# A factorization-machine layer in split float32: the loads of the first step spread over three queues, and one warm-up matmul fewer

## The chip, the cores and the metric

The kernel runs on one core of one Trainium2 chip. The metric is the device time of one execution in microseconds, taken as the median of several runs. Beside it there is one profiled execution, whose trace lists the instructions of each engine and the packets of the DMA queues. Times in the trace count from the span's start.

## The reference, cut to what matters

All arrays are float32. There are 1024 samples of 2048 features, and 512 outputs.

```python
sum_emb = sae_features @ emb                               # (1024, 2048) @ (2048, 512)
sum_sq  = sae_features * sae_features @ (emb * emb)
interaction = 0.5 * (sum_emb * sum_emb - sum_sq)
h = jax.nn.relu(interaction @ mlp1_w.T + mlp1_b)
interaction_out = h @ mlp2_w.T + mlp2_b
linear_out = sae_features @ linear_w.T + linear_b
return linear_out + interaction_out
```

## The kernel before, in words

The host transposes and tiles the arrays: `xT`, `emb` and `linT` are each 16 tiles of 128 features (128 partitions). The large products are computed by a seven-product scheme on halves of the operands. Their first phase has seven products of four steps each, 28 steps (`SL_STEPS`). A step takes two tiles of features. It multiplies a stationary block of 128 x 512 per tile, half embeddings (columns 0 to 255) and half linear weights (columns 256 to 511), with a moving block of 512 samples. The squares' product follows in 28 smaller steps (`Q_STEPS`), then the two small layers.

Each operand is split in two: a leading part (`..._hi`, a rounded cast, made by ScalarE, or by VectorE for the first samples) and the rest (`..._lo`, a subtraction on VectorE). One product of a block is then three matmuls, hi x hi, hi x lo and lo x hi. Four blocks of 128 outputs (`d`) and two tiles (`t`) give 24 matmuls per step.

Step 0 has an order of its own, since its data are the first to arrive. It uses feature tiles 8 and 9 (`t` = 0 and 1) and samples 0 to 511. Its six transfers have a semaphore each:

- `x0_loaded[0]` and `x0_loaded[1]`: samples of tiles 8 and 9, 256 KB each
- `e0_loaded` and `e1_loaded`: embeddings of tiles 8 and 9, 128 KB each
- `l0_loaded` and `l1_loaded`: linear weights of tiles 8 and 9, 128 KB each

TensorE first runs `WARM_UPS` matmuls of a tile of zeros (lines 438 to 440) into a bank that is overwritten later. Then it takes the embeddings of tile 8 without a split, in plain float32, as soon as `x0_loaded[0]` and `e0_loaded` have come (lines 446 to 450); each of these two matmuls shows as two pieces in the trace. Then come three groups of six matmuls (lines 451 to 467): tile 8 with the linear weights, tile 9 with the embeddings, tile 9 with the linear weights. The casts of the three weight blocks are on ScalarE (lines 769 to 774), each behind the wait for its transfer, in that order. VectorE's order (lines 1027 to 1033) is: cast and rest of the samples of tile 8, cast of the samples of tile 9, rest of the weights of the first and the second group, rest of the samples of tile 9, rest of the weights of the third group. Engines run their instructions in order, so VectorE's rest for the first group stands behind the cast of tile 9's samples and its wait.

Before the change SyncE issues the samples of tile 8, the linear weights of tile 8 and the embeddings of tile 9 (lines 326 to 328), and behind them the loads of step 1 (lines 330 to 333) and of all later steps. ScalarE issues the embeddings of tile 8, the samples of tile 9 and the linear weights of tile 9 (lines 766 to 768) and then loads its function table. GpSimd issues only additions within memory by DMA (lines 383 to 407), late in the kernel; before the first of these it has nothing to do.

Of the kernel before, what the change touches and what calls it, by code (L numbers as in the profile page):

```python
# [21 lines left out]
A12, A21, A11, A22 = range(4)  # L22
# [37 lines left out]
def build(nc, xT, emb, linT, w1T, w2T, bias, outT):  # L60
# [3 lines left out]
    NB = 512  # L64
    H = B // NB
    BANKS = DT * H
    NH = D // 2
    assert BANKS == 8 and H == 2 and KT == 16 and DT == 4
    RESULTS = [(j, 0, NB) for j in (4, 5, 6, 7, 0, 1, 2)] + [(3, 0, NB // 2), (3, NB // 2, NB)]
    WARM_UPS = 7  # L70
    KB = 1024

    with ExitStack() as ctx:
        def sem(name):
            return ctx.enter_context(nc.semaphore(name))
# [9 lines left out]
        def at(name, shape, kb, dt=F32):  # L85
            return nc.alloc_sbuf_tensor_at(name, shape, dt, offset=base + kb * KB)
# [6 lines left out]
        x = at("x", [P, 32, NB], X_AT)  # L93
        sig = at("sig", [P, 8, NB], SIG_AT)
        w_raw = [at(f"w_raw{op}", [P, RING * 2, NB], WRAW_AT + 12 * op) for op in range(2)]
# [40 lines left out]
        x0_loaded = [sem(f"x0_loaded{t}") for t in range(2)]  # L136
        e0_loaded = sem("e0_loaded")
        l0_loaded = sem("l0_loaded")
        e1_loaded = sem("e1_loaded")
        l1_loaded = sem("l1_loaded")  # L140
# [133 lines left out]
        def f_half(f, h):  # L274
            return f[:, 4 * h:4 * h + 4, :]
# [10 lines left out]
        @block.sync  # L286
        def _(sp):
            def load_x(q, j):
                kh, bh = X_HALVES[q]
                k = kh * 8 + 2 * j  # L290
                sp.dma_start(x_part(q, j), xT[k:k + 2, :, bh * NB:(bh + 1) * NB].rearrange("a p n -> p a n")
                             ).then_inc(x_loaded[q][j], 16)

            def load_w(n):
                if n >= RING + 2:
                    sp.wait_ge(w_lo_ready, n - RING)
                elif n == RING + 1:
                    sp.wait_ge(w1_halves_lo, 2)
                elif n == RING:
                    sp.wait_ge(w0_lo_ready, 3)  # L300
                    sp.wait_ge(e0_used, 1)
                i, j = divmod(n, STEPS)
                for op, (kh, nh) in enumerate(W_BLOCKS[i]):
                    k = kh * 8 + 2 * j
                    for src, c0 in ((emb, 0), (linT, NH)):
                        sp.dma_start(w_part(n, op)[:, :, c0:c0 + NH],
                                     src[k:k + 2, :, nh * NH:(nh + 1) * NH].rearrange("a p n -> p a n")
                                     ).then_inc(w_loaded[n % RING], 16)

            def load_again(q, j, loaded):  # L310

                sp.wait_ge(x_lo_ready, {A12: PD, A11: PF}[q] * STEPS + j)
                kh, bh = X_HALVES[q]
                k = kh * 8 + 2 * j
                sp.dma_start(x_part(q, j), xT[k:k + 2, :, bh * NB:(bh + 1) * NB].rearrange("a p n -> p a n")
                             ).then_inc(loaded[j], 16)

            def load_f(f, b):
                kh, nh = divmod(b, 2)
                for h in range(2):  # L320
                    k = kh * 8 + 4 * h
                    sp.dma_start(f_half(f, h), emb[k:k + 4, :, nh * NH:(nh + 1) * NH].rearrange("a p n -> p a n")
                                 ).then_inc(f_loaded[b][h], 16)


            sp.dma_start(x[:, A12 * 8, :], xT[8, :, 0:NB]).then_inc(x0_loaded[0], 16)
            sp.dma_start(w_raw[0][:, 0, NH:], linT[8, :, 0:NH]).then_inc(l0_loaded, 16)
            sp.dma_start(w_raw[0][:, 1, 0:NH], emb[9, :, 0:NH]).then_inc(e1_loaded, 16)

            for t in range(2):  # L330
                sp.dma_start(x[:, A12 * 8 + 2 + t, :], xT[10 + t, :, 0:NB]).then_inc(x1_loaded[t], 16)
                for src, c0 in ((emb, 0), (linT, NH)):
                    sp.dma_start(w_raw[0][:, 2 + t, c0:c0 + NH], src[10 + t, :, 0:NH]).then_inc(w1_landed[t], 16)
            for n in range(2, SL_STEPS):
                i, j = divmod(n, STEPS)
                if i == PB:
                    load_x(A12, j)
                if i == PA:
                    load_x(A11, j)
                load_w(n)  # L340
                if n == 3:
                    sp.dma_start(b_sb[:], bias).then_inc(b_loaded, 16)

                if 4 <= n < 10:
                    load_x((A21, A22)[n % 2], (n - 4) // 2)
                if n == 10:
                    load_x(A21, 3)
                    load_x(A22, 3)

                if 19 <= n < 19 + STEPS:  # L350
                    load_again(A12, n - 19, r12_loaded)
                if 23 <= n < 23 + STEPS:
                    load_again(A11, n - 23, r11_loaded)
                if n == 25:
                    sp.wait_ge(w_combined, w_combinings(PF * STEPS + STEPS - 1))
                    load_f(f11, 0)
                if n == 26:
                    sp.wait_ge(w_combined, w_combinings(PG * STEPS + 1))
                    load_f(f21, 2)
            sp.wait_ge(w_combined, w_combinings(PG * STEPS + 3))  # L360
            load_f(f12, 1)
            sp.wait_ge(w_lo_ready, SL_STEPS - 1)
            load_f(f22, 3)

            sp.wait_ge(qx_lo_ready, (QE + 1) * STEPS)
            for j in range(STEPS):
                sp.wait_ge(z4_summed[j], 16)
            sp.dma_start(w1_raw[:], w1T.rearrange("t p n -> p t n")).then_inc(w1_loaded, 16)
            sp.dma_start(w2_raw[:], w2T.rearrange("t p n -> p t n")).then_inc(w2_loaded, 16)

            for n, (j, c0, c1) in enumerate(RESULTS):
                h, o = divmod(j, DT)
                sp.wait_ge(y_ready, n + 1)
                sp.dma_start(outT[o, :, h * NB + c0:h * NB + c1], lin[:, j, c0:c1]).then_inc(stored, 16)
            sp.wait_ge(stored, 16 * len(RESULTS))

        @block.gpsimd
        def _(gp):

            def sum_z1(j):  # L380
                gp.wait_ge(z1_begun, j + 1)
                gp.wait_ge(r_squared[A22], j + 1)
                gp.dma_start(sig_part(j), x_part(A22, j), accum_op=ALU.add).then_inc(z1_summed[j], 16)

            def sum_z3(j):
                gp.wait_ge(r_squared[A21], j + 1)
                gp.wait_ge(r_squared[A11], j + 1)
                gp.dma_start(x_part(A21, j), x_part(A11, j), accum_op=ALU.add).then_inc(z3_summed[j], 16)

            def sum_z2(j):  # L390

                gp.wait_ge(z1_summed[j], 16)
                gp.wait_ge(z3_summed[j], 16)
                gp.wait_ge(qx_lo_ready, j + 1)
                gp.dma_start(x_part(A11, j), sig_part(j), accum_op=ALU.add).then_inc(z2_summed[j], 16)

            def sum_z4(j):

                gp.wait_ge(z2_summed[j], 16)
                gp.wait_ge(qx_lo_ready, STEPS + j + 1)  # L400
                gp.dma_start(x_part(A12, j), x_part(A11, j), accum_op=ALU.add).then_inc(z4_summed[j], 16)

            def sum_t4(h):

                gp.wait_ge(t2_ready, h + 1)
                gp.wait_ge(qw_lo_ready, 2 * QB + h + 1)
                gp.dma_start(f_half(f21, h), f_half(f11, h), accum_op=ALU.add).then_inc(t4_summed[h], 16)

            for j in range(3):
                sum_z3(j)  # L410
            sum_z1(0)
            sum_z1(1)
            sum_z3(3)
            sum_z2(0)
            sum_z1(2)
            sum_z2(1)
            sum_z1(3)
            sum_z2(2)
            sum_z2(3)
            sum_z4(0)  # L420
            sum_z4(1)
            sum_t4(0)
            sum_z4(2)
            sum_z4(3)
            sum_t4(1)

        @block.tensor
        def _(pe):
# [9 lines left out]
            pe.wait_ge(zeros_ready, 1)  # L438
            for _ in range(WARM_UPS):
                nc.tensor.matmul(psum[:, BANKS - 1, :], zeros[:, 0:P], zeros[:], start=True, stop=True)  # L440
# [182 lines left out]
        def _(eng):  # L623
# [140 lines left out]
                nc.scalar.copy(qm_hi[m % Q_RING][:], q_source(m)).then_inc(qx_hi_ready, 1)  # L764

            eng.dma_start(w_raw[0][:, 0, 0:NH], emb[8, :, 0:NH]).then_inc(e0_loaded, 16)
            eng.dma_start(x[:, A12 * 8 + 1, :], xT[9, :, 0:NB]).then_inc(x0_loaded[1], 16)
            eng.dma_start(w_raw[0][:, 1, NH:], linT[9, :, 0:NH]).then_inc(l1_loaded, 16)
            eng.wait_ge(l0_loaded, 16)
            nc.scalar.copy(sta_hi[0][:, 0, NH:], w_raw[0][:, 0, NH:]).then_inc(w0_hi_ready, 1)  # L770
            eng.wait_ge(e1_loaded, 16)
# [402 lines left out]
```

## Time and profile before

| what | value |
|---|---|
| median of 3 runs | 279.33 us |
| the three runs | 279.15, 279.33, 280.28 us |
| profiled execution | 279.17 us |
| its span, first to last instruction | 277.4 us |
| TensorE busy | 273.4 us (99%) |
| VectorE busy | 211.9 us (76%) |
| ScalarE busy | 161.5 us (58%) |
| GpSimd busy | 16.0 us (6%) |
| DMA, mean over the span | 178 GB/s |

PE is TensorE, PEld its weight loads, DVE VectorE, ACT ScalarE, POOL GpSimd, SP SyncE; a name with q behind it is the part of the engine that issues DMAs. The busy time of PE is modelled from the starts of matmuls, so that waits in its stream are seen better in the weight loads. Of the rows below, those of a timeline give the start, the length, the engine, the line, the operation, the tile written and the tile read, and in brackets how long the engine had been idle and what ended that.

### The profile page before, as it was taken

The page shows a single profiled execution, that of the slowest core. Times are in us where ns is not written, and L with a number is a line of the kernel's source. Part 1 is how long each engine was busy: PE and PEld are TensorE (multiplying, and loading weights), DVE is VectorE, ACT ScalarE, POOL GpSimd, SP SyncE. Part 2 cuts the span into 40 slices and gives each one's busy share as a digit, 9 for nine tenths or more (in the row PEclk, how much of TensorE's full clock was granted, in tenths as well). Part 3 has the DMA queues.
Part 4 walks back from the last instruction along what each step waited for, and adds up shares of the span by engine and source line. Part 5 has one row for each costly group of instructions (what it writes and reads, how often), then busy time and mean ns, then how long its engine had stood idle before and what let it go on. Part 6 is the DMA issues. An engine that isn't in the chain of part 4 may idle for free.

```text
span 277.4 us, 3244 instructions
## 1 busy us (share of the span) xinstructions
PE 273.4 (99%) x1205; PEld 223.9 (81%) x1205; DVE 211.9 (76%) x214; ACT 161.5 (58%) x180; POOL 16.0 (6%) x22
## 2 busy tenths in 40 slices
PE   8999999999999999999999999999999999999995
PEld 3888888888888888888888888888888888888885
DVE  3865378999977686994960699989979999789253
ACT  2556532554454447757975997596496553789100
POOL 0000000000000000000123314600000000000000
PEclk9999999999999999999999999999999999999999
DMA  6999989724244898679799999999500000000034
GB/s 195 375 368 374 363 298 285 245 76 150 81 151 152 249 288 284 209 192 364 206 247 255 211 211 184 192 203 206 216 1 0 2 0 0 2 0 0 0 141 164
DMA packets 35535, 49.50 MB, mean 178 GB/s; under 512 B 2368, under 2 KB 25152, under 8 KB 35520
## 3 DMA queue, kind: packets, MB, share of 16 engines
q1 hardware_dynamic: 32496, 39.34, 43.2%
q0 software_dynamic: 2592, 9.44, 17.8%
q10 hardware_dynamic: 432, 0.52, 0.7%
q8 instruction: 10, 0.16, 0.2%
q14 instruction: 5, 0.04, 0.0%
HBM read 37.75 MB, written 2.10 MB: 144 GB/s over the span
## 4 chain that ended last, share of the span: by engine, by line
PE 99%; DVE 0%; issue 0%
PE psum L430 90%; PE psum L569 8%; PE psum L440 1%; DVE lin L1140 0%; DVE zeros L1011 0%
## 5 line engine op out<-in xcount | busy, mean ns | idle before, releaser
L430 PE MATMUL psum<-mov_hi,sta_hi 128*128 128x512 f32 x222 | 85.0, 389 | 0.0
L430 PE MATMUL psum<-mov_hi,sta_lo 128*128 128x512 f32 x222 | 84.9, 389 | 0.0
L430 PE MATMUL psum<-mov_lo,sta_hi 128*128 128x512 f32 x222 | 84.9, 389 | 0.0
L430 PEld LDWEIGHTS psum<-mov_hi,sta_hi 128*128 128x128 f32 x222 | 41.6, 188 | 9.4 <-issue 0.7
L430 PEld LDWEIGHTS psum<-mov_lo,sta_hi 128*128 128x128 f32 x222 | 41.6, 188 | 8.8
L430 PEld LDWEIGHTS psum<-mov_hi,sta_lo 128*128 128x128 f32 x222 | 41.6, 188 | 8.6 <-DVE sta_lo L1024 0.2
L430 PE MATMUL psum<-qm_hi,qs_hi 128*128 128x512 f32 x112 | 43.6, 389 | 0.0
L430 PE MATMUL psum<-qm_lo,qs_hi 128*128 128x512 f32 x112 | 43.6, 389 | 0.0
L430 PE MATMUL psum<-qm_hi,qs_lo 128*128 128x512 f32 x112 | 43.6, 389 | 0.0
L635 ACT CAST sta_hi<-w_raw 128x1024 fp32r<-128x1024 f32 x18 | 19.0, 1055 | 30.9 <-PE psum L430 22.9
L907 DVE TENSOR_TENSOR sta_lo<-w_raw,sta_hi 128x1024 fp32r<-128x1024 f32 x18 | 22.0, 1224 | 16.1 <-ACT sta_hi L635 16.1
L938 DVE TENSOR_TENSOR qm_lo<-x,qm_hi 128x1024 fp32r<-128x1024 f32 x24 | 29.1, 1221 | 3.0 <-ACT qm_hi L764 3.0
L764 ACT CAST qm_hi<-x 128x1024 fp32r<-128x1024 f32 x24 | 24.6, 1045 | 0.0
L430 PEld LDWEIGHTS psum<-qm_hi,qs_hi 128*128 128x128 f32 x112 | 21.0, 188 | 4.4
L430 PEld LDWEIGHTS psum<-qm_lo,qs_hi 128*128 128x128 f32 x112 | 21.0, 188 | 4.4
L430 PEld LDWEIGHTS psum<-qm_hi,qs_lo 128*128 128x128 f32 x112 | 21.0, 188 | 4.3
L912 DVE TENSOR_TENSOR mov_lo<-x,mov_hi 128x1024 fp32r<-128x1024 f32 x18 | 22.0, 1220 | 0.6 <-ACT mov_hi L780 0.6
L635 ACT CAST sta_hi<-tau 128x1024 fp32r<-128x1024 f32 x8 | 8.4, 1055 | 22.1 <-PE psum L430 15.3
L934 DVE TENSOR_TENSOR qs_lo<-f,qs_hi 128x1024 fp32r<-128x1024 f32 x8 | 9.8, 1225 | 11.2 <-ACT qs_hi L753 11.2
L642 ACT CAST mov_hi<-x 128x1024 fp32r<-128x1024 f32 x17 | 17.8, 1050 | 0.0
L683 ACT ACTIVATE x<-x 128x1024 f32<-128x1024 f32 x16 | 16.1, 1051 | 0.0
L753 ACT CAST qs_hi<-f 128x1024 fp32r<-128x1024 f32 x8 | 8.4, 1056 | 13.1 <-PE psum L430 13.1
(96 smaller groups left out, 346.2 us busy)
## 6 DMA issues: line engine op xcount, KB each, us to landing
x<-xT SPq DMA_DIRECT2D x22, 512.0 KB, 7.4
w_raw<-emb SPq DMA_DIRECT2D x34, 256.0 KB, 4.3
w_raw<-linT SPq DMA_DIRECT2D x34, 256.0 KB, 5.2
f<-emb SPq DMA_DIRECT2D x8, 512.0 KB, 7.8
x<-x POOLq DMA_DIRECT2D x8, 512.0 KB, 9.0
sig<-x POOLq DMA_DIRECT2D x4, 512.0 KB, 9.2
x<-sig POOLq DMA_DIRECT2D x4, 512.0 KB, 7.1
outT<-lin SPq DMA_DIRECT2D x7, 256.0 KB, 2.1
```

What stands on the lines that cost most here:

```text
L430: return nc.tensor.matmul(psum[:, bank, :], sta[:, st, d * P:(d + 1) * P], mov[:, mt, :], start=start, stop=stop, skip_group_check=skip)
L440: nc.tensor.matmul(psum[:, BANKS - 1, :], zeros[:, 0:P], zeros[:], start=True, stop=True)
L569: return nc.tensor.matmul(psum[:, bank, c0:c1], w[:, t, o * P:(o + 1) * P], m[h][:, t, c0:c1], start=start, stop=stop, skip_group_check=True)
L635: nc.scalar.copy(sta_hi[n % RING][:], w_source(n)).then_inc(w_hi_ready, 2 if n == 2 else 1)
L642: nc.scalar.copy(mov_hi[n % RING][:], x_source(n)).then_inc(x_hi_ready, 1)
L683: nc.scalar.activation(x_part(q, j), x_part(q, j), ACT.Square).then_inc(r_squared[q], 1)
L753: nc.scalar.copy(qs_hi[p % 2][:], f_source(p)).then_inc(qw_hi_ready, 1)
L764: nc.scalar.copy(qm_hi[m % Q_RING][:], q_source(m)).then_inc(qx_hi_ready, 1)
L907: nc.vector.tensor_tensor(sta_lo[n % RING][:], source, sta_hi[n % RING][:].bitcast(F32), ALU.subtract).then_inc(w_lo_ready, 2 if n == 2 el ...
L912: nc.vector.tensor_tensor(mov_lo[n % RING][:], source, mov_hi[n % RING][:].bitcast(F32), ALU.subtract).then_inc(x_lo_ready, 2 if n == 2 el ...
L934: nc.vector.tensor_tensor(qs_lo[p % 2][:], f_source(p), hi, ALU.subtract).then_inc(qw_lo_ready, 1)
L938: nc.vector.tensor_tensor(qm_lo[m % Q_RING][:], q_source(m), qm_hi[m % Q_RING][:].bitcast(F32), ALU.subtract).then_inc(qx_lo_ready, 1)
```

## The change

Of the six transfers of step 0, the two of the linear weights go to GpSimd's queue, ahead of its additions. SyncE issues the samples of both tiles and then the loads of step 1 as before; ScalarE issues the embeddings of both tiles. `WARM_UPS` is 6 instead of 7. All waits, casts and products stay as they are.

```diff
-    WARM_UPS = 7
+    WARM_UPS = 6
...
             sp.dma_start(x[:, A12 * 8, :], xT[8, :, 0:NB]).then_inc(x0_loaded[0], 16)
-            sp.dma_start(w_raw[0][:, 0, NH:], linT[8, :, 0:NH]).then_inc(l0_loaded, 16)
-            sp.dma_start(w_raw[0][:, 1, 0:NH], emb[9, :, 0:NH]).then_inc(e1_loaded, 16)
+            sp.dma_start(x[:, A12 * 8 + 1, :], xT[9, :, 0:NB]).then_inc(x0_loaded[1], 16)
...
+            gp.dma_start(w_raw[0][:, 0, NH:], linT[8, :, 0:NH]).then_inc(l0_loaded, 16)
+            gp.dma_start(w_raw[0][:, 1, NH:], linT[9, :, 0:NH]).then_inc(l1_loaded, 16)
 
             for j in range(3):
                 sum_z3(j)
...
             eng.dma_start(w_raw[0][:, 0, 0:NH], emb[8, :, 0:NH]).then_inc(e0_loaded, 16)
-            eng.dma_start(x[:, A12 * 8 + 1, :], xT[9, :, 0:NB]).then_inc(x0_loaded[1], 16)
-            eng.dma_start(w_raw[0][:, 1, NH:], linT[9, :, 0:NH]).then_inc(l1_loaded, 16)
+            eng.dma_start(w_raw[0][:, 1, 0:NH], emb[9, :, 0:NH]).then_inc(e1_loaded, 16)
             eng.wait_ge(l0_loaded, 16)
```

## Rows read from the trace of the kernel before

**Rows 1.** The page: span, busy time of TensorE, granted clock in 40 slices.
```profile
span 277.4 us, 3244 instructions
PE 273.4 (99%) x1205; PEld 223.9 (81%) x1205; DVE 211.9 (76%) x214; ACT 161.5 (58%) x180; POOL 16.0 (6%) x22
PEclk9999999999999999999999999999999999999999
```

**Rows 2.** The chain that ended last, in order of time: start, us, what.
```profile
0.86 0.28 DVE zeros L1011
...
1.19 3.12 PE psum L440 x7
4.31 248.28 PE psum L430 x1090
252.60 21.98 PE psum L569 x108
```

**Rows 3.** Timeline of TensorE's opening: weight loads, and two groups of step 1.
```profile
4.25 0.30 PEld L430 LDWEIGHTS psum<-x,w_raw 128*128 128x128 f32 x2 [0.80 <-DMA x<-xT]
...
4.79 0.19 PEld L430 LDWEIGHTS psum<-x,w_raw 128*128 128x128 f32 x1 [0.24 <-issue]
...
5.21 0.19 PEld L430 LDWEIGHTS psum<-x,w_raw 128*128 128x128 f32 x1 [0.24 <-issue]
...
6.10 0.30 PEld L430 LDWEIGHTS psum<-mov_hi,sta_hi 128*128 128x128 f32 x2 [0.69 <-issue]
...
7.03 0.30 PEld L430 LDWEIGHTS psum<-mov_hi,sta_lo 128*128 128x128 f32 x2 [0.17 <-DVE sta_lo L1024]
...
10.36 1.07 PE L430 MATMUL psum<-mov_hi,sta_hi 128*128 128x512 f32 x4
...
11.26 1.07 PE L430 MATMUL psum<-mov_hi,sta_lo 128*128 128x512 f32 x4
```

**Rows 4.** Timeline of ScalarE and VectorE in step 0.
```profile
5.58 0.41 ACT L770 CAST sta_hi<-w_raw 128x256 fp32r<-128x256 f32 x1 [2.16 <-DMA w_raw<-linT]
...
6.22 0.43 DVE L1015 CAST mov_hi<-x 128x512 fp32r<-128x512 f32 x1 [1.06 <-DMA x<-xT]
...
6.56 0.42 DVE L1024 TENSOR_TENSOR sta_lo<-w_raw,sta_hi 128x256 fp32r<-128x256 f32 x1
```

**Rows 5.** Issues in the timeline; then times to landing: ScalarE's two (KB, us), line 326.
```profile
0.73 0.40 ACTq L766 DMA_DIRECT2D w_raw<-emb  x1
0.74 0.38 SPq L326 DMA_DIRECT2D x<-xT  x1
...
1.16 0.46 ACTq L767 DMA_DIRECT2D x<-xT  x1
1.18 0.42 SPq L327 DMA_DIRECT2D w_raw<-linT  x1
...
x<-xT ACTq DMA_DIRECT2D x1, 256.0 KB, 5.0
w_raw<-emb ACTq DMA_DIRECT2D x1, 128.0 KB, 3.4
...
DMA to landing us min/median/max: 3.2/3.2/3.2
```

**Rows 6.** Stretches of the opening; the last columns are granted clock, DMA share, GB/s.
```profile
1.75:2.00 0.25, 0.25 (x2) 0.00 (x0) 0.00 (x0) 0.00 (x0) 0.00 (x0) 1.00 0.51 152
2.00:3.00 1.00, 1.00 (x4) 0.43 (x3) 0.00 (x0) 0.86 (x1) 0.00 (x0) 1.00 0.83 218
3.00:4.00 1.00, 1.00 (x4) 0.17 (x2) 0.00 (x0) 0.42 (x1) 0.00 (x0) 1.00 0.94 303
```

**Rows 7.** GpSimd's first DMA (timeline), a stretch behind it, landing of line 388.
```profile
135.67 1.00 POOL L388 DMA_DIRECT2D x<-x  x1 [135.23 <-ACT x L683]
...
137.00:137.25 0.25, 0.25 (x2) 0.21 (x2) 0.25 (x2) 0.25 (x1) 0.00 (x0) 1.00 0.17 33
...
DMA to landing us min/median/max: 5.0/8.0/11.3
```

## The prediction
> **What bounds the kernel now.** I read the page's busy shares first, then the chain of waits over the whole span. TensorE is busy 99% of 277.4 us [rows 1]. The chain is one unbroken run of matmuls: from 1.19 the zero matmuls, from 4.31 the kernel's own products for 248.28 us, from 252.60 the last layer for 21.98 us [rows 2]. No other engine appears in it between the first and the last matmul. So the end moves one for one with whatever delays or advances TensorE in the opening, and with nothing else the change touches: a load that is earlier or later but covered is worth zero.
>
> The change lies in the opening, so next I read the timeline of the first 11 us. The weight loads show where TensorE really waits, since the ends of matmuls are modelled. The first product's weights go in at 4.25, after 0.80 us of waiting for a DMA; the weight loads of its later pieces stand at 4.79 and 5.21, the next product's at 6.10 and one more, held by VectorE's sta_lo, at 7.03 [rows 3]. A group of four in the steady stream takes 11.26 - 10.36 = 0.90 us [rows 3], 0.226 us each.
>
> The opening's idle time follows. From the first product's start (4.28) to step 1's first (10.36) is 6.08 us. The work in it is four float32 pieces at 5.21 - 4.79 = 0.42 us (1.70 with rounding) and 18 products of step 0 at 0.226 (4.07), together 5.77. That leaves 0.31 us. About 0.11 of it is the first weight load before the first piece can run (4.25 to the 4.79 - 0.42 = 4.37 at which that piece must have begun); it stays. **So at most 0.20 us of stall can vanish behind the first product.** It is in two places. At 6.10 TensorE waits for ScalarE's cast of the linear weights of tile 8, which ran 5.58 to 5.99 after waiting 2.16 us for their DMA [rows 4]. At 7.03 it waits for the sta_lo that VectorE made at 6.56, and VectorE was late because in its order the cast of x tile 9 stands ahead, and that waited for its DMA until 6.22 [rows 4].
>
> **The change part by part.**
>
> *One zero matmul fewer.* Seven take 1.19 to 4.31; at 512 columns in 3.12/7, about 0.43 us each (the last one's drain included), they run at the 1.2 GHz level, although the page prints a granted clock at full in every slice [rows 1, 2]; 0.226 us in the steady stream is the 2.4 GHz level. Six end near 3.88. The first product can't use that 0.43 us by itself: its data landed at 0.74 + 3.2 = 3.94 (x tile 8) and 0.73 + 3.4 = 4.13 (embeddings) [rows 5]. With unchanged landings it starts at 4.25 as before, and the matmul taken away leaves a hole instead of a gain. Worth: 0 at 4.13; up to -0.4 if both land by 3.75; nothing is lost but the cover for the clock (a rival below).
>
> *x tile 8 and the embeddings of tile 8 stay first in their queues, but a third queue joins them.* Issue times don't change (0.74, 0.73). In the DMA rows traffic begins in 1.75:2.00 and runs at 218 and then 303 GB/s with a busy share of 0.83 and 0.94 [rows 6], so there is little room for a third stream. Before, about 0.56 MB had moved by 4.00 (0.25 us at 152, one at 218, one at 303), of which the first pair is 0.39 MB: 0.17 MB belonged to transfers further back. If none of that stood in the way, the pair would be complete at about 3.4 and, with the 0.3 to 0.5 us from there to the landing, be there at 3.75: -0.4. If GpSimd's 128 KB is interleaved with the pair from its first packet on, up to 88 KB of it come ahead of the pair's last packets, 0.3 us at 303 GB/s; all 128 KB would be 0.42: +0.4. I take +0.15, nearer to the loaded end, as the share of 0.9 says that bandwidth and not issue is scarce.
>
> *Linear weights of tile 8 on GpSimd's queue.* The trace has no such load in the opening. GpSimd's nearest row is the one at 135.67, on a quiet chip: 1.00 us of issue work, first packets in 137.00:137.25, so about 1.5 us from issue to first packet [rows 7]; SyncE's and ScalarE's issue at 0.73 shows traffic from 1.75, so 1.0 us [rows 5, 6]. GpSimd is 0.5 us slower, and the 128 KB on ScalarE's queue took 3.4 [rows 5]: 3.9 after an issue at about 0.75 (if GpSimd starts with the other two, which its rows can't show), landing at 4.65, against 5.58 before [rows 4]. From below 3.4 (4.15). From above, 512 KB with an addition took 5.0 at best and 8.0 in the median [rows 7]: 5.75, 0.17 us later than before, and 8.75. The value taken is the one nearest to a quiet 128 KB. Landing at 4.65 puts the cast's end at about 5.1, in cover of the first product: the 6.10 wait goes.
>
> *Linear weights of tile 9 on GpSimd's queue.* At most 1.00 us behind the first, so about 5.65 by the same sum. Its products are the last six of step 0, which start 6 x 0.226 before 10.36, at 9.0: some 3 us of cover, even with the cast of 0.41. Worth 0. From above (5.0 and 8.0) 6.75 and 9.75; only the last would stall, by about 1.3.
>
> *x tile 9 second on SyncE's queue, the embeddings of tile 9 second on ScalarE's.* x tile 9 was issued at 1.16 and took 5.0; now it is issued at 1.18 [rows 5], behind 256 KB rather than 128 KB, but what goes with it is only this step's 1 MB. At 0.56 MB by 4.00 and 200 to 300 GB/s from there, 1 MB is through between 5.5 and 6.2: it lands 0.6 us earlier up to equally late. The embeddings move up a place. Then VectorE's sta_lo is ready by 6.95 at the latest, and TensorE, which starts 0.15 later, needs it at about 7.15: that stall goes too. If x tile 9 comes 0.5 later instead, the stall grows by about 0.35.
>
> *Queues passed.* SyncE issues one DMA fewer, so everything behind moves up by 1.18 - 0.74 = 0.44 us; ScalarE also one fewer, so its table load starts as much earlier. Both have cover: worth 0. On GpSimd the two loads stand ahead of accumulating DMAs whose waits release them at 135.67 [rows 7]: worth 0.
>
> The Trainium skill (DMA: Bandwidth & Descriptors, section "Issuing engines are not separate DMA queues") says that all issuing engines share the same sixteen DMA engines and that spreading issues saves issue time alone. The shares of 0.83 and 0.94 in [rows 6] agree. By that rule the gain would be only the earlier issue of tile 8's linear weights and of the embeddings, 0.4 us each, both under cover, and the result zero.
>
> **Sum.** +0.15 (first pair) - 0.20 (two stalls) = -0.05 us. The profiled execution took 279.17 us; 279.12. The median of the runs is 279.33, 0.16 above that execution, which would give 279.28. I predict 279.2: no change that can be measured.
>
> **Rivals.**
>
> *The gain comes in full.* The pair lands by 3.75, the matmuls of zeros end just ahead, both stalls go: -0.4 - 0.2, 278.6. For it: 0.17 MB of other traffic stood beside the pair. Against: that traffic is replaced, not removed, since this step's 1 MB is the same. Chance 0.12.
>
> *GpSimd's first load is late (slower).* Place: TensorE behind the first float32 product, waiting for the cast of tile 8's linear weights. It decides from a landing at 5.6 on; each microsecond beyond is a microsecond on the end. At 8.0 after issue it lands at 8.75: +3.2, 282.3; midway between 5.0 and 8.0, at 7.25: +1.7, 280.8. For it: GpSimd's medians. Against: those are four times the bytes, with an addition, beside other traffic. Chance 0.07. The Trainium skill (SBUF — State Buffer, section "SBUF: two separate sides") says that VectorE in some modes keeps GpSimd from writing its DMA descriptors; here only the fill of zeros at 0.86, 0.28 us long [rows 2], overlaps, so by that rule 4.65 becomes about 4.95, still under cover, and no run here shows such a wait.
>
> *TensorE's clock rises later (slower).* With six zero matmuls TensorE sits idle from about 3.9 to 4.25 or later, just where the pace now changes from 0.43 to 0.226 us. If the two float32 products (1.70 us of pieces) then run at the 1.2 GHz level, they take 1.7 us more: 280.8. For it: the hole comes exactly there. Against: TensorE is busy from 1.19 almost as long as before, and the hole is a few tenths. Chance 0.08.
>
> *Forecast:* 0.73.
>
> **How the numbers follow.** The forecast's own bounds are -0.6 and +0.6 (pair +0.4, x tile 9 +0.35, less what vanishes), 278.5 to 279.9 with the 0.16 between execution and median. The runs shown reach 280.28 for an unchanged kernel, and half of the clock rival lies below 280.6. Range 278.5 to 280.6. A measurement of this kernel can tell 0.5%, 1.4 us, from no change. Slower by more: most of the GpSimd case and the worse part of the clock case, 0.10. Faster by more would need TensorE to start before its data can arrive: 0.03. Within: 0.87.
>
> **What would show it.** Right: first product's weights at 4.2 to 4.6 after a hole in TensorE, no wait at the two later places, step 1's first product at 10.2 to 10.5, GpSimd's first load landed by 5. Wrong: ScalarE's first cast after 5.6, pieces of the float32 products at 0.85 us, or step 1 starting more than 1 us away from 10.36.

## The result, and the profile after

The changed kernel takes 280.24 us in the median of 12 runs (280.06 to 281.26), the kernel before 279.62 in 12 runs beside it (279.15 to 280.28): ratio 1.0029, 95% interval 1.0018 to 1.0039. It is a little slower, and the interval leaves out 1, where no change was forecast. The profiled execution took 281.26 us with a span of 279.5, the slowest of the twelve; 1.0 us of it is a second wait told below.

The page after, its span and its chain by engine [rows 1]:

```profile
span 279.5 us, 3242 instructions
PE 273.7 (98%) x1204; PEld 224.0 (80%) x1204; DVE 211.9 (76%) x214; ACT 161.4 (58%) x180; POOL 17.1 (6%) x24
...
PE 79%; DMA 11%; DVE 4%; SPq 4%; issue 1%; ACT 1%; DVEq 0%; ACTq 0%
```

TensorE's busy time is the same within 0.3 us, and the span is 2.1 longer: TensorE waits. The chain, 99% TensorE before, now runs through SyncE's issues and loads as far as 55.84, where that second wait ends, so in this trace it says nothing of the opening. The timeline of the opening does (the rows that answer to [rows 3, 4]; the last line is the time from issue to landing of the load of line 409, GpSimd's first):

```profile
1.26 0.71 POOL L409 DMA_DIRECT2D w_raw<-linT  x1 [0.82 <-POOLq L1170]
...
1.96 0.58 POOL L410 DMA_DIRECT2D w_raw<-linT  x1
...
3.86 0.43 DVE L1017 CAST mov_hi<-x 128x512 fp32r<-128x512 f32 x1 [2.73 <-DMA x<-xT]
...
4.12 0.50 PEld L433 LDWEIGHTS psum<-x,w_raw 128*128 128x128 f32 x2 [1.09 <-DMA x<-xT]
...
4.93 0.19 PEld L433 LDWEIGHTS psum<-x,w_raw 128*128 128x128 f32 x1 [0.32 <-issue]
...
5.36 0.19 PEld L433 LDWEIGHTS psum<-x,w_raw 128*128 128x128 f32 x1 [0.24 <-issue]
6.03 0.43 DVE L1017 CAST mov_hi<-x 128x512 fp32r<-128x512 f32 x1 [1.01 <-DMA x<-xT]
...
6.72 0.40 ACT L772 CAST sta_hi<-w_raw 128x256 fp32r<-128x256 f32 x1 [3.78 <-DMA w_raw<-linT]
...
7.27 0.70 PE L433 MATMUL psum<-mov_hi,sta_hi 128*128 128x512 f32 x2 [0.89 <-ACT sta_hi L772]
...
11.45 1.07 PE L433 MATMUL psum<-mov_hi,sta_hi 128*128 128x512 f32 x4
...
DMA to landing us min/median/max: 5.4/5.4/5.4
```

The linear weights of tile 8 land for the cast at 6.72 instead of 5.58. TensorE takes up their product at 7.27 instead of 6.13, and step 1 begins at 11.45 instead of 10.36. That 1.09 us is what the opening loses in this pair of traces. VectorE was idle for 2.73 us before 3.86, while both of GpSimd's issues ran (1.26 to 2.54), so VectorE didn't hold them up.

### The profile page after: what moved, and what is told of

The parts are those of the page before. It is cut to its first block, busy times and chain, and to the rows that moved or that the text cites. A ratio compares the mean times of both kernels' runs of the same rounds, so it can differ in the third digit from the quotient of the medians.

```text
span 279.5 us, 3242 instructions
## 1 busy us (share of the span) xinstructions
PE 273.7 (98%) x1204; PEld 224.0 (80%) x1204; DVE 211.9 (76%) x214; ACT 161.4 (58%) x180; POOL 17.1 (6%) x24
## 4 chain that ended last, share of the span: by engine, by line
PE 79%; DMA 11%; DVE 4%; SPq 4%; issue 1%; ACT 1%; DVEq 0%; ACTq 0%
PE psum L433 71%; DMA w_raw<-linT 11%; PE psum L572 8%; SPq L306 2%; DVE sta_lo L909 2%; DVE sig L877 1%; ACT sta_hi L638 1%; SPq L332 1%; DVE s L926 0%; DVE mov_lo L914 0%; SPq L330 0%; SPq L291 0%; DVE lin L926 0%; DVE lin L1142 0%; SPq L327 0%
```

## The experiments

Theory: GpSimd's first load lands late, and the end follows it. Rivals: the missing seventh matmul of zeros costs through the clock; a third queue slows the other two. Within the theory it is open why the load is late.

**Six matmuls of zeros alone.**

```diff
-    WARM_UPS = 7
+    WARM_UPS = 6
```

> The kernel before with six matmuls of zeros; the queues stay as before. Theory (GpSimd's first load is late): no change within 0.2 us, ratio 1.000, step 1's first product at 10.3 to 10.5. Rival (the hole left by the seventh matmul costs): the pieces of the float32 product are stretched, and 0.2 us or more of the changed kernel's 1.09 us at step 1 is here.

279.59 us; ratio 0.9998 (0.9985 to 1.0011). The time shows no part of the loss. The trace still missed the expectation: step 1 began at 11.01, because pieces of the float32 product took 0.85 us instead of 0.42:

```profile
4.09 0.50 PEld L430 LDWEIGHTS psum<-x,w_raw 128*128 128x128 f32 x2 [1.07 <-DMA x<-xT]
5.11 0.34 PEld L430 LDWEIGHTS psum<-x,w_raw 128*128 128x128 f32 x1 [0.52 <-issue]
5.96 0.26 PEld L430 LDWEIGHTS psum<-x,w_raw 128*128 128x128 f32 x1 [0.52 <-issue]
6.46 0.19 PEld L430 LDWEIGHTS psum<-mov_hi,sta_hi 128*128 128x128 f32 x1 [0.24 <-issue]
```

From 5.11 to 5.96 are 0.85 us, a piece at half pace, the 1.2 GHz level; from 6.46 to the next weight load, at 6.89, are 0.43, the full one. That looks like the clock rival, but three traces below show the same with seven matmuls of zeros.

**The queues alone.** The changed kernel with `WARM_UPS = 7`.

> The changed kernel with seven matmuls of zeros, so the queues alone. Theory: as slow as the changed kernel, ratio 1.002 to 1.004, GpSimd's first load landed at about 6.6 and step 1's first product at 11.3 to 11.5. Rival (the hole costs): part of the loss goes, step 1 at 10.9 or earlier.

280.16 us; ratio 1.0021 (1.0011 to 1.0031). GpSimd's load landed at 6.6 (1.26 + 5.3), ScalarE's cast began at 6.64 and step 1 at 11.36, all as the theory had it, here with the float32 pieces at full pace. The chain that ended last goes from GpSimd's load through ScalarE's cast into one run of matmuls:

```profile
1.26 5.35 DMA w_raw<-linT
...
6.64 0.41 ACT sta_hi L772
...
7.19 246.41 PE psum L433 x1086
253.60 21.98 PE psum L572 x108
```

The queues make the loss; the zeros don't.

**Only tile 9's linear weights on GpSimd.**

```diff
             sp.dma_start(x[:, A12 * 8, :], xT[8, :, 0:NB]).then_inc(x0_loaded[0], 16)
+            sp.dma_start(w_raw[0][:, 0, NH:], linT[8, :, 0:NH]).then_inc(l0_loaded, 16)
             sp.dma_start(x[:, A12 * 8 + 1, :], xT[9, :, 0:NB]).then_inc(x0_loaded[1], 16)
...
-            gp.dma_start(w_raw[0][:, 0, NH:], linT[8, :, 0:NH]).then_inc(l0_loaded, 16)
```

> The changed kernel with the linear weights of tile 8 back on SyncE, second there as before; only those of tile 9 stay on GpSimd. Theory: the loss is gone, ratio 0.999 to 1.001; GpSimd's load lands near 6.6 and is still covered; step 1 at 10.2 to 10.5. Rival (a third queue slows the others): the first pair and the samples of tile 9 come later and part of the 1.09 us stays.

279.84 us; ratio 1.0009 (0.9999 to 1.0020): most of the loss is gone in the median, but step 1 began at 11.18 and not by 10.5. The wait has moved:

```profile
4.93 0.40 ACT L772 CAST sta_hi<-w_raw 128x256 fp32r<-128x256 f32 x1 [1.99 <-DMA w_raw<-linT]
...
6.33 0.41 ACT L776 CAST sta_hi<-w_raw 128x256 fp32r<-128x256 f32 x1 [0.61 <-DMA w_raw<-linT]
...
7.05 0.43 DVE L1017 CAST mov_hi<-x 128x512 fp32r<-128x512 f32 x1 [2.02 <-DMA x<-xT]
...
7.87 0.73 PE L433 MATMUL psum<-mov_hi,sta_lo 128*128 128x512 f32 x2 [0.83 <-DVE sta_lo L1026]
```

Tile 8's linear weights are there at 4.93, GpSimd's load at 6.3 is covered, but the samples of tile 9, now third on SyncE, come at 7.05, and VectorE's order puts the first group's sta_lo behind them: 0.83 us. So part of the rival's sign came: the samples are later, though the first pair isn't (4.13 against 4.25). Ahead of these samples, issued at 1.65, stand both GpSimd's 128 KB, issued at 1.26, and the weights that SyncE issues second; this run doesn't part the two.

**GpSimd's load alone on the DMA engines.**

```diff
+            sp.wait_ge(l0_loaded, 16)
             sp.dma_start(x[:, A12 * 8, :], xT[8, :, 0:NB]).then_inc(x0_loaded[0], 16)
...
+            eng.wait_ge(l0_loaded, 16)
             eng.dma_start(w_raw[0][:, 0, 0:NH], emb[8, :, 0:NH]).then_inc(e0_loaded, 16)
```

> SyncE and ScalarE issue nothing until GpSimd's first load has landed, so that it has the DMA engines to itself. Its time is not of interest, only its packets. If the delay is GpSimd's own at its first DMA: first packet again about 3.7 us after the issue (at about 5), landing at about 5.5 to 6. If it is crowding by the other two queues: first packet about 1.5 us after the issue (near 2.8), landing before 4.

Crowding. The issue is again at 1.26, and q0, GpSimd's queue, has its first packets in the stretch 2.50 to 2.75, 1.2 to 1.5 us later:

```profile
q0 software_dynamic: 6, 0.02, 50.7%
```

The load landed after 2.6 us, at 3.86. In the changed kernel the first five microseconds hold none of q0's packets. Its queues in 0 to 5.0 (q1 is SyncE's, q10 ScalarE's), then in 5.0 to 5.1 (packets, MB, share of 16 engines):

```profile
q1 hardware_dynamic: 273, 0.51, 42.9%
q10 hardware_dynamic: 218, 0.21, 13.4%
...
q0 software_dynamic: 3, 0.01, 39.1%
```

By 5.0, 0.72 MB have moved, and the two loads that SyncE and ScalarE had each issued ahead of GpSimd's 1.26 are 0.79 MB: nearly all of them went first, the second load of both queues too.

**A small load on GpSimd's queue later on.**

```diff
             gp.dma_start(w_raw[0][:, 1, NH:], linT[9, :, 0:NH]).then_inc(l1_loaded, 16)
+            gp.wait_ge(l1_loaded, 16)
+            gp.dma_start(b_sb[:], bias).then_inc(b_loaded, 16)
...
-                if n == 3:
-                    sp.dma_start(b_sb[:], bias).then_inc(b_loaded, 16)
```

> The changed kernel with the load of the biases (6 KB) moved from SyncE to GpSimd, issued there once both loads of linear weights have landed (about 7.9), when SyncE's loads fill the DMA engines. If only GpSimd's first DMA is slow: first packet about 1.5 us after this issue, landing in 2 to 3 us. If a queue beside full ones has to wait: 3.7 us or more to the first packet. The opening stays as in the changed kernel, step 1 at 11.3 to 11.5.

The issue, in the timeline:

```profile
8.04 0.54 POOL L410 DMA_DIRECT2D b_sb<-bias  x1 [5.49 <-DMA w_raw<-linT]
```

The queues in 12.00 to 12.25 (q0 has no packet between 8.0 and 12.0):

```profile
q1 hardware_dynamic: 44, 0.09, 102.2%
q0 software_dynamic: 7, 0.00, 4.7%
```

Four microseconds to the first packet of 6 KB, 5.1 to its landing, though it is GpSimd's third DMA: beside full queues GpSimd's load waited, first or not. By 12.0 SyncE's queue had moved 2.77 MB of the 3.15 MB issued there before 8.04, so most of it went first. The issue's own 0.54 us are no longer than the 0.58 of the second load in the opening, so the wait isn't GpSimd's work on the issue. Step 1 began at 11.13, earlier than expected, since GpSimd's first load had landed at 6.4 here; device time 279.94 us.

**The second loads held back.**

```diff
+            sp.wait_ge(x0_loaded[0], 16)
             sp.dma_start(x[:, A12 * 8 + 1, :], xT[9, :, 0:NB]).then_inc(x0_loaded[1], 16)
...
+            eng.wait_ge(x0_loaded[0], 16)
             eng.dma_start(w_raw[0][:, 1, 0:NH], emb[9, :, 0:NH]).then_inc(e1_loaded, 16)
```

> The changed kernel, with SyncE's and ScalarE's second loads (and all behind them) held until the first samples have landed, so that GpSimd's first load has only the first pair ahead of it. If the DMA engines serve in order of arrival: GpSimd's first packets come as soon as the pair's are through, near 3.3, and it lands at 4.2 to 4.7. If GpSimd's queue always gives way to the others: not before the others have nothing left, first packets well behind 4.

The queues in 3.00 to 3.25:

```profile
q10 hardware_dynamic: 43, 0.03, 38.4%
q0 software_dynamic: 8, 0.03, 32.2%
q1 hardware_dynamic: 23, 0.02, 25.8%
```

With only the first pair ahead, GpSimd's packets begin at 3.0, among the last of the pair's, and its load landed at 4.46 (1.26 + 3.2) as expected. So its queue doesn't always give way to the others; it comes after what was issued before it, and in the changed kernel that was also 0.39 MB of second loads. (What was held came too late instead: 280.79 us.)

**Other orders without the two loads on GpSimd.** First with tile 9's linear weights there, then with nothing there, both with seven matmuls of zeros:

```diff
-    WARM_UPS = 6
+    WARM_UPS = 7
...
-            gp.dma_start(w_raw[0][:, 0, NH:], linT[8, :, 0:NH]).then_inc(l0_loaded, 16)
...
             eng.dma_start(w_raw[0][:, 0, 0:NH], emb[8, :, 0:NH]).then_inc(e0_loaded, 16)
+            eng.dma_start(w_raw[0][:, 0, NH:], linT[8, :, 0:NH]).then_inc(l0_loaded, 16)
```

and for the second version also

```diff
             sp.dma_start(x[:, A12 * 8 + 1, :], xT[9, :, 0:NB]).then_inc(x0_loaded[1], 16)
+            sp.dma_start(w_raw[0][:, 1, 0:NH], emb[9, :, 0:NH]).then_inc(e1_loaded, 16)
...
-            gp.dma_start(w_raw[0][:, 1, NH:], linT[9, :, 0:NH]).then_inc(l1_loaded, 16)
...
-            eng.dma_start(w_raw[0][:, 1, 0:NH], emb[9, :, 0:NH]).then_inc(e1_loaded, 16)
+            eng.dma_start(w_raw[0][:, 1, NH:], linT[9, :, 0:NH]).then_inc(l1_loaded, 16)
```

> Seven matmuls of zeros; SyncE issues the samples of both tiles, ScalarE embeddings and linear weights of tile 8 and the embeddings of tile 9, GpSimd only the linear weights of tile 9. Theory: the linear weights of tile 8 land at about 5, both small stalls of the kernel before go, step 1 at 10.15 to 10.3, ratio 0.999 to 1.000. Rival (a third queue slows the others): step 1 after 10.4.

> Seven matmuls of zeros; SyncE issues the samples of both tiles and the embeddings of tile 9, ScalarE embeddings and linear weights of tile 8 and linear weights of tile 9; GpSimd nothing. Theory: as the version with one load on GpSimd, step 1 at 10.15 to 10.35, ratio 0.999 to 1.000: the gain comes from the order on the two queues, not from a third one. Rival (the third queue helps): slower than that version by 0.2 us or more.

280.10 us, ratio 1.0017 (1.0008 to 1.0026), and 279.68, ratio 1.0006 (0.9996 to 1.0015). Both expectations missed, with step 1 at 11.44 and 10.88; so it came after 10.4, the rival's sign, without a third queue too. Tile 8's linear weights landed at 6.3 and 6.1, though they were issued at 1.16 and 1.18, as early as in the kernel before. There, too, tile 9's samples were issued beside them, with the two queues exchanged. Each time the load on SyncE's queue came first: there the weights were taken up at 5.58 and the samples at 6.22, here the samples at 5.97 and 5.94 and the weights at 6.33 and 6.13. Why stays open. In the first version the embeddings of tile 9, third on ScalarE, came at 7.7, still in time. Nor did the third queue help: the version without it is the faster one in the median, by 0.42 us. Both traces have slow float32 pieces with seven matmuls of zeros (weight loads at 5.20 and 6.05 in the first version), which last about as long as the weights take to come; so the traces don't show what the late landing alone costs.

**VectorE's order in the kernel before.**

```diff
-            first_x_hi(1)
             first_w_lo(1, 0, NH, NB)
+            first_x_hi(1)
```

> The kernel before with one pair of VectorE's instructions exchanged: the rest of tile 8's linear weights ahead of the cast of tile 9's samples. It takes away the one stall of the kernel before that VectorE's order made. Theory (the opening alone sets the time): at most 0.1 us, ratio 0.999 to 1.000, too little to tell in the times; in the trace no wait of TensorE between the first product and step 1, whatever the pace of the float32 pieces. Rival (the stall moves on to the next wait): as much lost at the embeddings of tile 9.

279.41 us; ratio 0.9995 (0.9982 to 1.0009): not to be told from the kernel before. In its trace nothing waits between the first product and step 1, which still began at 11.44, with pieces of 0.85 us after seven matmuls of zeros:

```profile
5.36 0.34 PEld L430 LDWEIGHTS psum<-x,w_raw 128*128 128x128 f32 x1 [0.52 <-issue]
6.21 0.34 PEld L430 LDWEIGHTS psum<-x,w_raw 128*128 128x128 f32 x1 [0.52 <-issue]
```

So a late clock alone is worth about 1 us here.

**Both kernels once more.**

> The kernel before once more, for a second trace of it. Theory (the opening alone sets the time, and the pace of the float32 pieces sets its spread): device time is the start of step 1's first product plus 268.8 us, and that start is late by what the float32 pieces take beyond 0.42 us each. Rival (the spread is made later, in the loads): the start is 10.3 whatever the time.

> The kernel before, a third trace; the same is expected as of the second.

> The changed kernel once more, for a second trace. Theory: device time is the start of step 1's first product plus 268.8 us, the start at 11.2 to 11.5; the later stall of 1 us near 55 us in the first trace is no part of the change and is gone. Rival (the change makes that stall): it is there again.

| kernel | step 1 begins | device time | difference |
|---|---|---|---|
| before [rows 3] | 10.36 | 279.17 | 268.81 |
| before, second and third trace | 10.41, 10.48 | 279.23, 279.30 | 268.82, 268.82 |
| nothing on GpSimd | 10.88 | 279.71 | 268.83 |
| six zeros alone | 11.01 | 279.82 | 268.81 |
| small load on GpSimd | 11.13 | 279.94 | 268.81 |
| only tile 9 on GpSimd | 11.18 | 279.99 | 268.81 |
| queues alone | 11.36 | 280.17 | 268.81 |
| VectorE's order; tile 8 on ScalarE | 11.44, 11.44 | 280.25, 280.25 | 268.81, 268.81 |
| changed, second trace | 11.21 | 280.42 | 269.21 |
| changed, first trace | 11.45 | 281.26 | 269.81 |

(Of the two kernels whose loads were held, which are not in it, the first fits too, 14.85 and 268.82; in the second SyncE's later loads came late as well, and TensorE waited again at 17 us.) In ten of these twelve traces the time is the opening plus 268.81 to 268.83 us. Both further traces of the kernel before have float32 pieces near full pace and times near its lowest, so they bear out the sum; that a late clock makes its longer times is read only from the trace of the kernel that differs in VectorE's order alone. (The kernel before, run once beside the changed kernel's second trace but without a trace of its own, took 280.38.)

The two exceptions are both the changed kernel, and there the last expectation failed: a later wait is there again, 0.4 us after 1.0. In the first trace:

```profile
49.16 1.22 DVE L904 TENSOR_TENSOR tau<-w_raw,w_raw 128x1024 f32<-128x1024 f32 x1 [3.08 <-DMA w_raw<-linT]
...
55.81 0.19 PEld L433 LDWEIGHTS psum<-mov_hi,sta_hi 128*128 128x128 f32 x1 [1.10 <-issue]
```

A load of linear weights lets VectorE start that subtraction at 49.16 and in the second trace at 48.34, in the other traces of this table between 46.1 and 47.1, and TensorE waits near 55. The traces of the same queues with seven zeros, and with the small load, don't have it, and none of the twelve runs with seven zeros is above 280.40, so it isn't plainly a part of the change. Why these two have it stays open. Eight of the changed kernel's twelve runs lie in 280.06 to 280.35, which leaves little room for it there.

## Why the prediction was wrong

**The step that failed: the landing of GpSimd's first load.** I took 4.65; it was 6.66 (1.26 + 5.4). Two terms were mis-sized. GpSimd began at 1.26, not at about 0.75: 0.5 us. From issue to landing it took 5.4, not 3.9: 1.5 us. The row at 135.67 [rows 7] gave 1.5 us from issue to first packet, and the load that had the engines to itself confirms it. But that row is of a quiet moment, and I carried it into a stretch where I had myself read a DMA share of 0.9 [rows 6]. I priced the crowding for the first pair and not for the load that came last into it. I had the bytes interleave from GpSimd's first packet on; they came after nearly all that was issued before. The measured 280.24 lies within my range by luck: its upper end, 280.6, came from the spread of the unchanged kernel and the clock rival, and my sum held no delay from this load. Two of my signs of being wrong came: ScalarE's first cast after 5.6, and step 1 more than 1 us away.

**The rival that named it came true, with its own price.** It said that from a landing at 5.6 on each microsecond is one on the end. 6.66 - 5.58 is 1.08; step 1 moved by 1.09. I gave it 0.07, for the GpSimd rows at hand were of 512 KB with an addition. Their 5.0 as the upper neighbour was below the 5.4 measured; 128 KB alone is light, but what stood ahead of it was not.

**The first pair.** I took +0.15 for a third stream in its way; its first weights went in at 4.12 and, in the trace of the queues alone, at 4.09, against 4.25. The traffic that was to crowd it came only at 5.0. Whether the pair comes earlier can't be told: 4.09 to 4.34 in five traces with the old queues, 4.09 to 4.24 in four with the changed ones. A gain couldn't have paid anyway, since TensorE then waited for the other weights.

**The two stalls.** The second one did vanish, but under the longer wait. The first one grew from hundredths to 0.89.

**The linear weights of tile 9.** Taken up at 7.83, about 5.9 after the issue at 1.96, instead of landing at 5.65, and still covered, as the 3 us of cover said.

**The zeros and the clock.** A hole was forecast to cost nothing, and no cost shows (0.9998). The clock rival was right that a late rise costs, but took 1.7 us where the traces show up to about 1, and was wrong on its cause: it comes with seven zeros too. It is also the likeliest reason why 1.09 us in the opening became 0.62 in the medians. That is argued, from the spreads that follow and the trace with VectorE's order exchanged, since none of the longer times of the kernel before was caught in a trace. A late clock delays the float32 product by up to 1 us, and in the kernel before that goes straight to the end, so that its runs spread from 279.05 to 280.54. In the changed kernel TensorE waits for GpSimd's load until about 7 anyway, and the delay is hidden in that wait. Its second trace shows it: the float32 product is stretched (weight loads at 4.24, 5.26 and 5.85), yet step 1 begins 4.71 us behind ScalarE's cast at 6.50, against 4.73 in the first trace. The queues alone spread only from 279.97 to 280.40. Lowest against lowest, the change costs 280.06 - 279.15 = 0.91.

**The rule I weighed.** The Trainium skill (DMA: Bandwidth & Descriptors, section "Issuing engines are not separate DMA queues") says that loads from all issuing engines run interleaved on the same sixteen DMA engines, so that spreading them saves issue time alone. The traces agree that GpSimd's queue is no lane of its own, with 5.1 us for 6 KB on a queue that was otherwise empty. They differ on the interleaving: GpSimd's first load had no packet before 5.0. I read the rule as "no gain"; on the engine that issued last it was a loss.

## What to carry to other kernels

A further issuing engine was not a further lane here: GpSimd's loads came behind what the others had issued before them. So don't put the load that is needed next on the engine that issues last. Where a step's data arrive at the rate of the DMA engines, look at the order of its loads over all queues together, and expect an exchange to move the wait to the load that is now last. No order tried here beat that of the kernel before. Take the latency of a queue from a stretch as crowded as the one it is moved into.

## What the runs showed of the hardware

- GpSimd's first issue in the kernel stands at 1.26 us, SyncE's and ScalarE's at 0.74 and 0.73. On free engines its first packets came 1.2 to 1.5 us after the issue, in the crowded opening after 3.7, under SyncE's full stream after 4.0.
- Some executions find TensorE at the slow level for pieces of its first float32 product and others at the full one, with six and with seven matmuls of zeros ahead: 0.85 or 0.42 us a piece. The page's granted clock shows full in both; the distances of the weight loads tell.
- Of two loads issued side by side at 1.16 to 1.18, one on SyncE's and one on ScalarE's queue, the one on SyncE's came first in the kernel before (5.58 against 6.22) and in both orders that exchange them (5.97 against 6.33, 5.94 against 6.13).
